# Second layer of an expert tile with the row tile as outer loop

## Chip, core and metric

One core of a Trainium2 chip runs the whole program. The metric is the device time of one execution in microseconds (us). A core's engines run their own instruction queues in order and meet through semaphores: TensorE (PE in the profile; its weight loads are the row PEld), VectorE (DVE), ScalarE (ACT), GpSimd (POOL), and SyncE (SP), which issues transfers.

## What is computed

A block of a transformer on 8 sequences of 512 rows of 256 numbers: a modulated mixer, and behind it a mixture of experts, on which the change bears. Each row goes to the two best of 8 experts, and the two outputs are added with their weights:

```python
    logits = jnp.einsum('bsd,ed->bse', tgt, Wr) + br
    top_v, top_i = jax.lax.top_k(logits, 2)
    top_w = jax.nn.softmax(top_v, axis=-1)
    router_w = jnp.sum(jax.nn.one_hot(top_i, 8) * top_w[..., None], axis=-2)
    h = jax.nn.relu(jnp.einsum('bsd,efd->bsef', tgt, W1) + b1)
    o = jnp.einsum('bsef,edf->bsed', h, W2) + b2
    tgt2 = jnp.einsum('bsed,bse->bsd', o, router_w)
    return _layer_norm(tgt + tgt2, gamma, beta)
```

Here 256 numbers go up to 1024 hidden ones and back to 256 in each expert.

## The kernel before

The mixer and the router run first, until about 320 us. The router scatters each row into the lists of its two experts. The lists are then worked off in tiles of T = 256 rows, which are TS = 2 row tiles of 128 (index j); 36 tiles in this input, the first three before the lists are complete. A matrix is held as two f16 halves (high and low), so that each product is three matmuls: `three()`, L294 to L300. Work on tile g, whose number is a register in the loops:

- SyncE loads the rows (`load_rows`, L443) and, once `meta_used` tells that the old ones were read, their weights and numbers (`load_meta`, L447).
- TensorE runs `layer1(g)` (48 matmuls of 256 columns, L1885 to L1893), `turn_m(g + 1)` (four transposes of the next tile, L1875) and `layer2(g)` (48 matmuls, L1895 to L1908). `layer2` goes over KF = 8 chunks c of the hidden layer, and for each over the two row tiles j, which gather in banks 4 and 5. It waits once for the y_w of the tile before (the banks are then free), and at each chunk for `hm_lo`, which comes once per pair of chunks. At its end one increment of `y_ps` tells that both row tiles are complete.
- ScalarE applies bias and relu (`hidden`, L923), and VectorE makes the two halves of a pair of chunks: a cast (L1411) and a subtraction (L1413), four times per tile. Then both turn to the next tile's transposed rows (L915, L1404).
- At the first tile of an expert both also split the weights of the expert after the next (ACT L838, DVE L1300) before VectorE comes to `weighted_rows`.
- VectorE weights the result, `weighted_rows(g)`, L1416 to L1423: y_w = bank x weight + b2w, one operation per row tile.
- GpSimd, before that, prepares the weights of the tile in `tile_weights` (small steps L639, L642, L645; then b2w at L648, 128x512 numbers), waits in `rows_free` for the scatters of the tile before, and in `tile_add` copies the row numbers (L658), waits for both y_w and scatters the two row tiles by an indirect transfer that adds into the sum (L662).

`yw_done` counts y_w operations and starts at 1. `wait_alone` (L325) is a wait followed by an empty instruction. After the last tile the sums are read back, normalised and stored (756 to 798 us).

Of the kernel before, what the change touches and what calls it, by code (L numbers as in the profile page):

```python
# [42 lines left out]
def adaln_kernel(nc, x, in_wT, convT, conv_b, ln_g, ln_b, fcT, fc_b, cproj, cproj_b, outT,  # L43
                 WrT, br, W1T, b1, W2T, b2, gamma, beta, cT, wmod, out):
    NB, SEQ, D = x.shape
    INNER = outT.shape[0]
    NE, _, FF = W1T.shape
    TAPS = convT.shape[1] // (INNER // 2)
    G = P // 2
    KD, KI, KF, SUB = D // P, INNER // P, FF // P, SEQ // P  # L50
# [3 lines left out]
    TS = T // P  # L54
# [15 lines left out]
    with ExitStack() as ctx:  # L70
# [3 lines left out]
        def sem(name):  # L74
            return ctx.enter_context(nc.semaphore(name))
# [181 lines left out]
        S = {n: sem(n) for n in names}  # L257
# [36 lines left out]
        def three(pe, ps, stat, mov, first, last, lo_first=False):  # L294

            sh, sl = stat
            mh, ml = mov
            pe.matmul(ps, sh, mh, start=first, stop=False)  # L298
            pe.matmul(ps, sh, ml, start=False, stop=False)  # L299
            return pe.matmul(ps, sl, mh, start=False, stop=last)  # L300
# [24 lines left out]
        def wait_alone(eng, semaphore, value):  # L325

            eng.wait_ge(semaphore, value)
            eng.nop().then_inc(S["wait_passed"], 1)
# [165 lines left out]
        def _(pool):  # L494
# [161 lines left out]
            def tile_add(g, rows):  # L656

                pool.tensor_copy(idcur[:, :], rows[:, :, 0]).then_inc(S["meta_used"], 1)  # L658
                pool.wait_ge(S["meta_used"], g + 2)
                wait_alone(pool, S["yw_done"], g * TS + TS + 1)  # L660
                for j in range(TS):
                    pool.indirect_dma_start(  # L662
                        out=moe_acc, out_offset=bass.IndirectOffsetOnAxis(ap=idcur[:, j:j + 1], axis=0),
                        in_=y_w[:, j, :], in_offset=None, compute_op=ALU.add).then_inc(S["acc_added"], 16)
# [5 lines left out]
            def early_add(g):  # L670
                tile_add(g, meta_all[:, g, :, :])
# [23 lines left out]
            def expert(e, first, n):  # L695
                if e == 1:
                    keep_x1_last()
                with pool.Fori(0, n) as t:
                    g = pool.snap(first + t)
                    wait_alone(pool, S["meta_loaded"], (g + 1) * 16)  # L700
                    tile_weights(e, g, meta)
                    rows_free(g)
                    tile_add(g, meta)
# [22 lines left out]
        def _(act):  # L726
# [106 lines left out]
            def w_split(e, quarters=range(WQ)):  # L833

                act.wait_ge(W_LOADED[e % 2], (e // 2 + 1) * 32)
                for q in quarters:
                    c = slice(q * (WE // WQ), (q + 1) * (WE // WQ))
                    act.activation(split_of[e % 3][:, 0, c], stage_of[e % 2][:, c], ACT.Copy, scale=WS)\  # L838
                        .then_inc(S["w_conv"], 1)

            def w_next(e):

                if e == 1:
                    act.wait_ge(S["u_ps"], NB * KD)
                else:
                    act.wait_ge(S["w_ready"], (e - 1) * WQ)
                load_w(act, e)
# [64 lines left out]
            def xmT_hi(g):  # L912
                act.wait_ge(S["xmT_ps"], g + 2)
                ps = bank[7] if isinstance(g, int) and g == 0 else bank[6]
                act.activation(xmT[:, 0, :, :].rearrange("p k t -> p (k t)"), ps[:, :], ACT.Copy)\  # L915
                    .then_inc(S["xmT_hi"], 1)

            def hidden(e, g, c):
                if c % 2 == 0:
                    if c == 0:  # L920
                        act.wait_ge(S["hm_lo"], g * (KF // 2) + 1)
                    act.wait_ge(S["l1_ps"], g * (KF // 2) + c // 2 + 1)
                act.activation(hf[:, c, :], bank[c // 2][:, (c % 2) * T:(c % 2 + 1) * T], ACT.Relu,  # L923
                               bias=b1c[:, e * KF + c:e * KF + c + 1], scale=1 / WS)\
                    .then_inc(S["hf_done"], 1)
# [30 lines left out]
            def expert(e, first, n):  # L956
                with act.Fori(0, n) as t:
                    g = act.snap(first + t)
                    for c in range(KF):
                        hidden(e, g, c)  # L960
                    xmT_hi(g + 1)
                    if e + 2 < NE:

                        with act.If(t == 0):
                            act.wait_ge(S["y_ps"], first + 1)
                            w_split(e + 2)
                            if e + 4 < NE:
                                w_next(e + 4)

            experts(act, expert)  # L970


# [21 lines left out]
        def _(dve):  # L994
# [421 lines left out]
            def weighted_rows(g):  # L1416
                dve.wait_ge(S["b2w_done"], g + 1)
                dve.wait_ge(S["rows_added"], g + 1)
                dve.wait_ge(S["y_ps"], g + 2)
                for j in range(TS):  # L1420
                    dve.scalar_tensor_tensor(out=y_w[:, j, :], in0=bank[4 + j][:, 0:D],  # L1421
                                             scalar=wcur[:, j:j + 1], in1=b2w[:, j, :],
                                             op0=ALU.mult, op1=ALU.add).then_inc(S["yw_done"], 1)  # L1423
# [35 lines left out]
            chain_x1_last()  # L1459
            h2_last(b)  # L1460
            weighted_rows(0)
            h2T_lo(b)
            top2(b)
# [30 lines left out]

            w_split(1, range(WQ // 2))
            weighted_rows(1)
            for q in range(KF // 2):
                hidden(2, q)
            w_split(1, range(WQ // 2, WQ))
            xmT_lo(EARLY)  # L1500
            weighted_rows(2)

            def expert(e, first, n):
# [54 lines left out]
        def _(pe):  # L1558
# [295 lines left out]
            for s in range(2):  # L1854
                for m in range(KD):
                    o = (s * KD + m) * NB
                    for k in range(KD):
                        w = k * 6 * D + s * D + m * P
                        mm = pe.matmul(bank[4][:, o:o + NB], wmod_f[:, w:w + P], silu_c[:, k * NB:(k + 1) * NB],
                                       start=(k == 0), stop=(k == KD - 1))  # L1860
# [34 lines left out]
            def layer2(e, g):  # L1895

                def w2(hl, c):
                    o = KD * FF + c * D
                    return split_of[e % 3][:, hl, o:o + D]

                pe.wait_ge(S["yw_done"], g * TS + 1)
                for c in range(KF):
                    pe.wait_ge(S["hm_lo"], g * (KF // 2) + c // 2 + 2)
                    for j in range(TS):
                        mm = three(pe, bank[4 + j][:, 0:D],
                                   (hm[:, 0, c, j * P:(j + 1) * P], hm[:, 1, c, j * P:(j + 1) * P]),
                                   (w2(0, c), w2(1, c)), c == 0, c == KF - 1)
                mm.then_inc(S["y_ps"], 1)  # L1908

            pe.nop().then_inc(S["y_ps"], 1)  # L1910
            pe.nop().then_inc(S["xmT_ps"], 1)
            run(pe, body)
            spread_rstd(NB - 1)
# [7 lines left out]
            ranks(NB - 2)  # L1921
            out_proj(NB - 1, 3, False)
            layer2(0, 0)
            turn_h2(NB - 1)
            logits(NB - 1)
# [3 lines left out]
            layer1(0, 1)  # L1929
            turn_m(2)  # L1930
            layer2(0, 1)
            layer1(0, 2)
            layer2(0, 2)
            pe.wait_ge(S["tables_ready"], 1)
            turn_m(EARLY)
# [54 lines left out]
```

## Time and profile before

| | us |
|---|---|
| runs shown | 801.23, 800.13, 797.22; median 800.13 |
| profiled execution | 799.83, its span 798.1 |
| TensorE busy | 706.5 (89%) |
| VectorE, ScalarE, GpSimd busy | 550.9, 351.2, 417.5 |
| expert tiles, without mixer | about 330 to 756 |
| after the last matmul | 754 to 798 |

All times within the execution are counted from the start of its span. TensorE's busy time is that of overlapping matmuls, so a stretch at 100% says that there was no idle time in it. The engine's clock has two levels, and 1.00 in the column PEclk is the higher (2.4 GHz).

### The profile page before, as it was taken

To read this page: it belongs to the slowest core of one execution; us is meant where nothing else is said; L and a number is where in the kernel's file an instruction comes from. 1 tells how busy PE (TensorE), PEld (TensorE's weight loads), DVE (VectorE), ACT (ScalarE), POOL (GpSimd) and SP (SyncE) were. 2 spreads that over 40 slices of the span, in tenths; PEclk is the share of its full clock that TensorE was granted. 3 is DMA by queue.
4 is the path that set the end of the run, shared out by engine and by line. 5 is a ranking of instruction groups with operands and counts; after the bars stand their busy time and mean duration, and the time that the engine had idled before them with its cause. 6 is when DMAs were issued, how large, how long until landed. Compare 5 with 4: busy or idle time off the path is not lost.

```text
span 798.1 us, 18303 instructions
## 1 busy us (share of the span) xinstructions
PE 706.5 (89%) x6366; PEld 546.1 (68%) x6366; DVE 550.9 (69%) x1279; ACT 351.2 (44%) x694; POOL 417.5 (52%) x517
## 2 busy tenths in 40 slices
PE   4999999999998998869889999999999999999800
PEld 3466566665646564748768899988999898899700
DVE  6895687878786878877677555577655557655467
ACT  4444646454545453315444333345333335333245
POOL 1255247465564646575464565556555556555513
PEclk9999999999999999979999999999999999999955
DMA  8215072332322232538666333235332233332388
GB/s 293 79 54 164 1 228 78 123 115 85 105 87 74 89 100 88 193 94 285 188 190 188 53 53 51 49 51 144 53 53 47 47 51 41 55 53 47 86 256 178
DMA packets 72126, 85.13 MB, mean 107 GB/s; under 512 B 16248, under 2 KB 61576, under 8 KB 71952
## 3 DMA queue, kind: packets, MB, share of 16 engines
q1 hardware_dynamic: 45888, 44.12, 17.7%
q0 software_dynamic: 15600, 25.18, 16.7%
q10 hardware_dynamic: 10592, 15.25, 5.9%
q8 instruction: 26, 0.43, 0.2%
q14 instruction: 20, 0.16, 0.1%
HBM read 50.83 MB, written 33.69 MB: 106 GB/s over the span
## 4 chain that ended last, share of the span: by engine, by line
PE 50%; DVE 22%; issue 10%; ACT 8%; DMA 4%; POOL 3%; ACTq 1%; DVEq 1%; SPq 0%; POOLq 0%
PE bank L298 15%; PE bank L299 15%; PE bank L300 15%; DVE r_sb L1101 2%; DMA moe_sum<-y_w,idcur 2%; PE bank L1875 2%; DVE weight_pool L1300 2%; DMA xm<-expert_lists 1%; POOL x L552 1%; DVE newton L1044 1%; DVE fin_st L1520 1%; DVE front_pool L1300 1%; DVE rT L1106 1%; DVE sq L1411 1%; DVE newton L1042 1%
## 5 line engine op out<-in xcount | busy, mean ns | idle before, releaser
L923 ACT ACTIVATE r_sb<-bank,b1c 128x256 f32<-128x256 f32 x288 | 119.3, 473 | 226.6 <-PE bank L300 221.3
L662 POOL DMA_INDIRECT moe_sum<-y_w,idcur x72 | 118.9, 1651 | 159.8 <-DVE y_w L1421 132.3
L298 PE MATMUL bank<-xmT,weight_pool 128*128 128x256 f16 x400 | 110.1, 275 | 2.7 <-DVE xmT L1404 2.2
L298 PE MATMUL bank<-weight_pool,sq 128*128 128x256 f16 x400 | 109.8, 274 | 2.8 <-DVE sq L1413 2.7
L299 PE MATMUL bank<-xmT,weight_pool 128*128 128x256 f16 x400 | 110.1, 275 | 0.0
L300 PE MATMUL bank<-xmT,weight_pool 128*128 128x256 f16 x400 | 110.1, 275 | 0.0
L299 PE MATMUL bank<-weight_pool,sq 128*128 128x256 f16 x400 | 109.8, 274 | 0.0
L300 PE MATMUL bank<-weight_pool,sq 128*128 128x256 f16 x400 | 109.8, 274 | 0.0
L1413 DVE TENSOR_TENSOR sq<-r_sb,sq 128x512 f16<-128x512 f32 x144 | 103.0, 715 | 5.0
L1411 DVE CAST sq<-r_sb 128x512 f16<-128x512 f32 x144 | 66.1, 459 | 57.0 <-ACT r_sb L923 54.4
L1421 DVE SCALAR_TENSOR_TENSOR y_w<-bank,wcur,b2w 128x256 f32<-128x256 f32 x72 | 31.4, 477 | 83.7 <-PE bank L300 78.9
L579 POOL DMA_INDIRECT expert_lists<-h2x,slot_u x56 | 58.2, 1039 | 26.2 <-issue 17.6
L298 PE MATMUL bank<-xT,mixer_w 128*128 128x512 f16 x128 | 49.5, 387 | 3.0 <-DVE xT L1089 2.9
L298 PE MATMUL bank<-front_pool,sq 128*128 128x256 f16 x176 | 48.0, 273 | 2.4 <-DVE sq L1413 2.4
L299 PE MATMUL bank<-xT,mixer_w 128*128 128x512 f16 x128 | 49.5, 387 | 0.0
L300 PE MATMUL bank<-xT,mixer_w 128*128 128x512 f16 x128 | 49.1, 384 | 0.0
L298 PE MATMUL bank<-xmT,front_pool 128*128 128x256 f16 x176 | 48.0, 273 | 0.0
L299 PE MATMUL bank<-front_pool,sq 128*128 128x256 f16 x176 | 48.0, 273 | 0.0
L300 PE MATMUL bank<-front_pool,sq 128*128 128x256 f16 x176 | 48.0, 273 | 0.0
L299 PE MATMUL bank<-xmT,front_pool 128*128 128x256 f16 x176 | 48.0, 273 | 0.0
L300 PE MATMUL bank<-xmT,front_pool 128*128 128x256 f16 x176 | 48.0, 273 | 0.0
L552 POOL TENSOR_TENSOR x<-tmp,front_pool 128x256 f32<-128x256 f32 x28 | 20.8, 747 | 51.2 <-DVE tmp L1129 51.2
(269 smaller groups left out, 1803.1 us busy)
## 6 DMA issues: line engine op xcount, KB each, us to landing
xm<-expert_lists SPq DMA_DIRECT2D x37, 256.0 KB, 3.0
front_pool<-in_x SPq DMA_DIRECT2D x16, 512.0 KB, 3.7
mixer_w<-in_W1T ACTq DMA_DIRECT2D x4, 1024.0 KB, 4.9
mixer_w<-in_W2T ACTq DMA_DIRECT2D x4, 1024.0 KB, 8.1
out_x<-tmp POOLq DMA_DIRECT2D x7, 512.0 KB, 3.7
moe_sum<-h2x SPq DMA_DIRECT2D x7, 512.0 KB, 4.4
weight_pool<-in_W1T ACTq DMA_DIRECT2D x3, 1024.0 KB, 5.8
weight_pool<-in_W2T ACTq DMA_DIRECT2D x3, 1024.0 KB, 9.7
```

Of the source, the lines that this page charges most:

```text
L298: pe.matmul(ps, sh, mh, start=first, stop=False)
L299: pe.matmul(ps, sh, ml, start=False, stop=False)
L300: return pe.matmul(ps, sl, mh, start=False, stop=last)
L552: pool.tensor_tensor(x1[:, j, :], tmp[:, j, :], xr[:, j, :], ALU.add).then_inc(S["x1_done"], 1)
L579: pool.indirect_dma_start(out=gathered, out_offset=bass.IndirectOffsetOnAxis(ap=slot_u[:, k, j:j + 1], axis=0), in_=rows[:, j, :], in_offs ...
L662: pool.indirect_dma_start(out=moe_acc, out_offset=bass.IndirectOffsetOnAxis(ap=idcur[:, j:j + 1], axis=0), in_=y_w[:, j, :], in_offset=Non ...
L923: act.activation(hf[:, c, :], bank[c // 2][:, (c % 2) * T:(c % 2 + 1) * T], ACT.Relu, bias=b1c[:, e * KF + c:e * KF + c + 1], scale=1 / WS)\
L1101: dve.scalar_tensor_tensor(out=r_sb[:, c, :], in0=bank[4 + c][:, :], scalar=cb16[:, c:c + 1], in1=gate_sb[:, c, :], op0=ALU.add, op1=ALU.m ...
L1300: dve.scalar_tensor_tensor(out=split_of[e % 3][:, 1, c], in0=stage_of[e % 2][:, c], scalar=WS, in1=split_of[e % 3][:, 0, c], op0=ALU.mult, ...
L1411: dve.tensor_copy(hm[:, 0, 2 * q:2 * q + 2, :], pair).then_inc(S["hm_hi"], 1)
L1413: dve.tensor_tensor(hm[:, 1, 2 * q:2 * q + 2, :], pair, hm[:, 0, 2 * q:2 * q + 2, :], ALU.subtract).then_inc(S["hm_lo"], 1)
L1421: dve.scalar_tensor_tensor(out=y_w[:, j, :], in0=bank[4 + j][:, 0:D], scalar=wcur[:, j:j + 1], in1=b2w[:, j, :], op0=ALU.mult, op1=ALU.add ...
```

## The change

`layer2` has the row tile as its outer loop. The 24 matmuls of row tile 0 come first, then the 24 of row tile 1. The waits for `hm_lo` stand in row tile 0 alone. The wait for the banks is now one per row tile. `y_ps` is raised once per row tile, VectorE waits for each row tile's own, and GpSimd waits for each row tile's y_w before its scatter. ScalarE's threshold for `y_ps` and its starting value follow the new count.

```diff
@@ GpSimd, tile_add
-                wait_alone(pool, S["yw_done"], g * TS + TS + 1)
                 for j in range(TS):
+                    wait_alone(pool, S["yw_done"], g * TS + j + 2)
                     pool.indirect_dma_start(
@@ ScalarE, expert
-                            act.wait_ge(S["y_ps"], first + 1)
+                            act.wait_ge(S["y_ps"], (first + 1) * TS)
@@ VectorE, weighted_rows
-                dve.wait_ge(S["y_ps"], g + 2)
                 for j in range(TS):
+                    dve.wait_ge(S["y_ps"], (g + 1) * TS + j + 1)
                     dve.scalar_tensor_tensor(out=y_w[:, j, :], in0=bank[4 + j][:, 0:D],
@@ TensorE, layer2
-                pe.wait_ge(S["yw_done"], g * TS + 1)
-                for c in range(KF):
-                    pe.wait_ge(S["hm_lo"], g * (KF // 2) + c // 2 + 2)
-                    for j in range(TS):
+                for j in range(TS):
+                    pe.wait_ge(S["yw_done"], max(g * TS + j, 1) if isinstance(g, int) else g * TS + j)
+                    for c in range(KF):
+                        if j == 0:
+                            pe.wait_ge(S["hm_lo"], g * (KF // 2) + c // 2 + 2)
                         mm = three(pe, bank[4 + j][:, 0:D],
...
-                mm.then_inc(S["y_ps"], 1)
+                    mm.then_inc(S["y_ps"], 1)
```

On TensorE the start of `layer2` in an expert's loop stood so before. Of each chunk row tile 0 and row tile 1 follow each other, so a wait for `hm_lo` comes every six matmuls (three for each j):

```order
L298 MATMUL bank<-weight_pool,sq 128x256 [waits hm_lo]
L299 MATMUL bank<-weight_pool,sq 128x256
L300 MATMUL bank<-weight_pool,sq 128x256
L298 MATMUL bank<-weight_pool,sq 128x256
L299 MATMUL bank<-weight_pool,sq 128x256
L300 MATMUL bank<-weight_pool,sq 128x256
L298 MATMUL bank<-weight_pool,sq 128x256 [waits hm_lo]
```

The same place now, with row tile 0 alone:

```order
L298 MATMUL bank<-weight_pool,sq 128x256 [waits hm_lo]
L299 MATMUL bank<-weight_pool,sq 128x256
L300 MATMUL bank<-weight_pool,sq 128x256
L298 MATMUL bank<-weight_pool,sq 128x256 [waits hm_lo]
L299 MATMUL bank<-weight_pool,sq 128x256
L300 MATMUL bank<-weight_pool,sq 128x256
L1905 REGISTER_ALU
```

The next wait for `hm_lo` now comes after three matmuls, so a pair of chunks (two waits) is used up after 6 matmuls and not after 12.

On GpSimd the end of a tile in an expert's loop, before (-) and now (+). L658 copies the row numbers, L662 scatters a row tile:

```order
 L658 CAST idcur<-meta 128x2 [waits acc_added]
 L659 REGISTER_ALU
-L327 REGISTER_ALU [waits meta_used]
-L662 DMA moe_sum<-y_w,idcur 4352x256 [waits yw_done]
-L662 DMA moe_sum<-y_w,idcur 4352x256
+L662 DMA moe_sum<-y_w,idcur 4352x256 [waits meta_used,yw_done]
+L327 REGISTER_ALU
+L662 DMA moe_sum<-y_w,idcur 4352x256 [waits yw_done]
```

Each scatter now has a wait for its own y_w; the order of the work on the queue, with the next tile's L639 to L648 behind the second scatter, is the same.

## Rows read from the trace of the kernel before

**Rows 1.** Sums by stretch: stretch, its length, busy time (count) of each engine, clock, DMA.

```profile
385.00:415.00 30.00, 25.90 (x220) 21.84 (x219) 24.73 (x30) 15.04 (x26) 15.71 (x18) 0.94 0.60 170
...
440.00:530.00 90.00, 89.82 (x822) 80.54 (x821) 49.53 (x92) 32.13 (x76) 51.11 (x59) 1.00 0.32 52
```

**Rows 2.** Groups of y_w, 440 to 530 and 560 to 754 us: busy, mean | idle before, releaser.

```profile
L1421 DVE SCALAR_TENSOR_TENSOR y_w<-bank,wcur,b2w 128x256 f32<-128x256 f32 x16 | 7.0, 478 | 25.6 <-PE bank L300 25.6
...
L1421 DVE SCALAR_TENSOR_TENSOR y_w<-bank,wcur,b2w 128x256 f32<-128x256 f32 x36 | 15.7, 478 | 50.2 <-PE bank L300 50.2
```

**Rows 3.** TensorE in order of time (start, duration): layer 1, layer 2, next layer 1.

```profile
601.10 0.10 PEld L298 LDWEIGHTS bank<-xmT,weight_pool 128*128 128x128 f16 x1
...
606.78 0.10 PEld L298 LDWEIGHTS bank<-weight_pool,sq 128*128 128x128 f16 x1
...
606.89 0.27 PE L298 MATMUL bank<-weight_pool,sq 128*128 128x256 f16 x1
...
612.02 0.10 PEld L298 LDWEIGHTS bank<-xmT,weight_pool 128*128 128x128 f16 x1
```

**Rows 4.** VectorE's instructions in order of time, the same tile: [idle before <-releaser].

```profile
601.51 0.87 DVE L1421 SCALAR_TENSOR_TENSOR y_w<-bank,wcur,b2w 128x256 f32<-128x256 f32 x2 [3.15 <-PE bank L300]
...
604.12 0.69 DVE L1413 TENSOR_TENSOR sq<-r_sb,sq 128x512 f16<-128x512 f32 x1
604.90 0.43 DVE L1411 CAST sq<-r_sb 128x512 f16<-128x512 f32 x1
605.36 0.69 DVE L1413 TENSOR_TENSOR sq<-r_sb,sq 128x512 f16<-128x512 f32 x1
606.22 0.43 DVE L1411 CAST sq<-r_sb 128x512 f16<-128x512 f32 x1 [0.16 <-ACT r_sb L923]
...
607.98 0.69 DVE L1413 TENSOR_TENSOR sq<-r_sb,sq 128x512 f16<-128x512 f32 x1
608.59 0.68 DVE L1404 TENSOR_TENSOR xmT<-bank,xmT 128x512 f16<-128x512 f32 x1
```

**Rows 5.** GpSimd's instructions in order of time, the same tile.

```profile
603.22 1.64 POOL L662 DMA_INDIRECT moe_sum<-y_w,idcur  x1 [4.15 <-DVE y_w L1421]
605.16 1.60 POOL L662 DMA_INDIRECT moe_sum<-y_w,idcur  x1 [0.30 <-issue]
606.84 0.61 POOL L639 TENSOR_SCALAR w_first<-meta 128x2 f32<-128x2 f32 x1
...
608.08 0.65 POOL L645 TENSOR_TENSOR wcur<-w_first,meta 128x2 f32<-128x2 f32 x1
608.81 1.04 POOL L648 TENSOR_TENSOR b2w<-b2r,wcur 128x512 f32<-128x512 f32 x1
```

**Rows 6.** Two places where VectorE and GpSimd meet, in order of time.

```profile
401.62 3.30 DVE L1411 CAST sq<-r_sb 128x512 f16<-128x512 f32 x1
...
401.88 3.61 POOL L596 TENSOR_TENSOR x<-x,be_row 128x256 f32<-128x256 f32 x4
...
420.86 1.10 POOL L648 TENSOR_TENSOR b2w<-b2r,wcur 128x512 f32<-128x512 f32 x1
...
421.09 1.41 DVE L1413 TENSOR_TENSOR sq<-r_sb,sq 128x512 f16<-128x512 f32 x1
```

**Rows 7.** The tile behind a weight split: subtractions, first weight load of layer 2.

```profile
540.26 0.69 DVE L1413 TENSOR_TENSOR sq<-r_sb,sq 128x512 f16<-128x512 f32 x1
...
541.00 0.10 PEld L298 LDWEIGHTS bank<-weight_pool,sq 128*128 128x128 f16 x1 [0.35 <-DVE sq L1413]
...
543.47 0.69 DVE L1413 TENSOR_TENSOR sq<-r_sb,sq 128x512 f16<-128x512 f32 x1
```

**Rows 8.** The last tile's end: y_w on VectorE, scatters on GpSimd.

```profile
754.48 0.88 DVE L1421 SCALAR_TENSOR_TENSOR y_w<-bank,wcur,b2w 128x256 f32<-128x256 f32 x2 [3.11 <-PE bank L300]
...
756.18 1.64 POOL L662 DMA_INDIRECT moe_sum<-y_w,idcur  x1 [4.38 <-DVE y_w L1421]
758.12 1.57 POOL L662 DMA_INDIRECT moe_sum<-y_w,idcur  x1 [0.30 <-issue]
```

More of the change, by code:

```diff
@@ L1907, in layer2 @@
                                    (w2(0, c), w2(1, c)), c == 0, c == KF - 1)
-                mm.then_inc(S["y_ps"], 1)
-            pe.nop().then_inc(S["y_ps"], 1)
+                    mm.then_inc(S["y_ps"], 1)
+            pe.nop().then_inc(S["y_ps"], TS)
             pe.nop().then_inc(S["xmT_ps"], 1)
```

## The prediction

> **What bounds the kernel now.** I read the sums by stage first. From 440 to 530 us, with eight expert tiles in it, TensorE is busy 89.82 of 90.00 us at a granted clock of 1.00, while VectorE has 49.5 and GpSimd 51.1 us of work [rows 1]. So in the steady part nothing but TensorE's stream sets the time, and a change can only lose there, unless it shortens that stream; this one keeps all 96 matmuls of a tile. Next I took one tile apart. I count from the first weight load of its layer 1 (601.10 = 0). Layer 2 begins at 5.68, the next tile at 10.92, so layer 2's 48 matmuls take 5.24 us, 0.109 us each [rows 3]. VectorE's rows [rows 4] are the two y_w operations of the tile before (0.41 to 1.28), then the four pairs of chunks, each a cast L1411 (0.43) and a subtraction L1413 (0.69), 1.3 us apart because ScalarE feeds them so: subtractions at 3.02, 4.26 and on to the last at 6.88, done at 7.57. GpSimd's rows [rows 5] are the two scatters at 2.12 and 4.06, three small steps, and b2w (L648) from 7.71 to 8.75, after the last subtraction. That slot is the point of this prediction.
>
> **The wait for the hidden layer.** Layer 2 waits for each pair as it comes to it. Before, it uses 12 matmuls per pair and wants the last pair at 5.68 + 36 x 0.109 = 9.60, two microseconds after it is there. With row tile 0 first it uses 6 per pair and wants it at 5.68 + 18 x 0.109 = 7.64. A subtraction's end frees a weight load 0.05 us later: 540.26 + 0.69 = 540.95, load at 541.00 [rows 7]. So the last pair is usable at 7.62: it fits by 0.02 us, and by some 0.13 if one counts that a load runs 0.11 us ahead of its matmul (606.78 and 606.89 [rows 3]). The wait itself costs nothing in a steady tile, but its cover of two microseconds is gone. Whatever delays VectorE's pairs from now on is paid by TensorE.
>
> **The scatter, and what follows it on GpSimd's queue.** The y_w of row tile 0 and its scatter move into the second half of layer 2, where VectorE idles (3.15 us before each y_w) and GpSimd too (4.15 us before the first scatter) [rows 4, 5]. What is left after the last matmul is one y_w (0.41 to 0.89) and one scatter. From y_w's end to the scatter there are 0.84 us (602.38 to 603.22), then 1.6 us: it runs from 1.73 to 3.35, where the second one of before ran until 5.66. Its transfers land that much sooner too, which finds room (the DMA engines are at 0.32 of their time in the steady part [rows 1]) and frees rows_added earlier, on which nobody waits there. GpSimd's queue then goes straight on with the next tile's weights, now 2.3 us sooner, in the middle of VectorE's pairs. The small steps are held up there as they are now: L645 at 608.08 ended at 608.73, just behind the subtraction that ended at 608.67 [rows 4, 5]. So L639 at 3.43 ends behind the subtraction of pair 0 at 3.79, L642 behind the cast of pair 1 at 4.28, L645 behind its subtraction at 5.00, and b2w starts at about 5.08. The cast of pair 2 is due at 5.12.
>
> These two engines block each other. A subtraction that began at 421.09, while b2w ran from 420.86 to 421.96, took 1.41 us instead of 0.69 and ended 0.54 after b2w; a cast beside L596's four operations took 3.30 us instead of 0.43 [rows 6]. b2w's present slot is free of that, because the only operation beside it, L1404 (which reads PSUM), keeps its 0.68 us [rows 4, 5]. In the new slot the cast of pair 2 waits until 6.12 and ends at 6.40 (its 0.43 less the 0.15 that the blocked row saved), its subtraction ends at 7.12, and pair 3, back to back, at 8.19. TensorE loads for pair 3 at 8.24 instead of 7.64: 0.60 us, or 0.49 if the load's lead of 0.11 absorbs its part. I take **0.55 us per steady tile**. The place matters little: if the cast wins the gap of 0.04 us, the subtraction behind it is met instead, and pair 3 comes at about 8.06; only if b2w slips into the gap before pair 1's subtraction does the slack of 0.15 us per pair bring the loss down to about 0.15. These are my bounds: 0.15 and, with b2w and two small steps in the way, 0.75.
>
> The Trainium skill (SBUF — State Buffer, "SBUF: two separate sides") says that VectorE and GpSimd share one pair of ports as an exclusive lock: whoever starts first holds it for the whole instruction and the other blocks fully. By that the blocked operation would still need its whole 0.69 us after b2w, 0.15 more per tile than the row shows, and the sum below would be 816 instead of 812; I go by the row.
>
> How many tiles? Between 440 and 530 us there are 16 y_w operations (8 tiles) whose idle time is ended by TensorE alone; between 560 and 754 us there are 36 (18 tiles) with 50.2 us before them, which is 16 times 3.15 [rows 2]; the other two follow a weight split on VectorE and their GpSimd work comes late anyway. 24 tiles are sure, two more beside the splits are likely; I take 25: 25 x 0.55 = **+13.75 us** (3.75 to 18.75).
>
> **Tiles behind a weight split.** Where VectorE works off a split before y_w, its next pairs come late, back to back. In the tile at 541.00 the last subtraction ends at 544.16, 3.16 after the first load [rows 7]; before, that was needed at 3.92, now at 1.97. The tile ends at 3.16 + 0.05 + 30 x 0.109 = 6.48 instead of 5.24. About 0.5 of these 1.24 us TensorE would have lost already in the tile ahead, whose stall the late pairs hide: **+0.7**. The tiles from 385 us on, behind the first splits, are of this kind too, but there TensorE idles 4.1 of 30 us for other reasons [rows 1] (splits, transfers of rows), and the longer layer 2 mostly takes the place of that idle time; the scatter of row tile 0 also starts one y_w (0.4 us) earlier on that path. I take **+0.2**, between -1 and +2.
>
> **The end.** Before, the last scatter starts 758.12 - 754.48 = 3.64 us after the first y_w can start [rows 8]. Now it starts after one y_w (0.48) and the 0.82 from 755.36 to 756.18, so 1.30 after the last matmul allows it: **-2.3 us**. The transfers behind it keep their order.
>
> **Edits with no cost.** ScalarE's and VectorE's thresholds count two per tile instead of one and mean the same point. VectorE's second wait has only the next tile's pairs behind it, which need layer 1 first. TensorE's second wait, for the other y_w of the tile before, is over long before. GpSimd's second wait holds up only what follows the second scatter. 24 matmuls in a row into one bank should keep 0.109 us, as layer 1's do with no bank change for six.
>
> **The sum.** 799.83 (the profiled execution, 798.1 span and 1.7 around it; the median shown is 800.13, 0.3 more) + 13.75 + 0.7 + 0.2 - 2.3 = **812.2 us**.
>
> **Rivals.** (1) *No collision counts*: b2w still lands outside the pairs, since the scatter's preparation or a later wait keeps it back, or VectorE always gets in first and makes up the time. Then only -2.3, +0.7, +0.2 and a few tenths from the 0.02 us margin remain: 798 to 801. Against it: to be harmless b2w must start after 6.88 or so; nothing in the rows holds it for 1.8 us. (2) *The short wait alone*: no collision, but each of 36 tiles loses 0.1 to 0.2 us because a wait that is over 0.02 us ahead of need drains TensorE's queue: +3.6 to +7.2, 802 to 806. For it: the margin; against it: the load 0.05 us after its release, and the lead of 0.11 us. (3) *Faster*: the pairs hold, and the earlier scatters also end the waits for row transfers in the transitions. The end gives 2.3, TensorE's idle time from 385 to 415 us gives 2 of its 4.1 us: 795.5. It decides if b2w gets clear of VectorE and no late pair stalls row tile 0; the tile at 541.00 speaks against that. (4) *The change doesn't do what it says*: behind a split, y_w of both row tiles comes after layer 2's end, and nothing is scattered early. That holds for some eight of 36 tiles, not for the steady ones.
>
> **How the numbers follow.** The forecast has 0.66 (805 to 818), the first rival 0.19, the second 0.08, the third 0.05, and 0.02 is left for worse, as a lower granted clock after more stalls. Half a per cent, 4 us, is about what a measurement of this kernel can tell from no change, so 796.1 to 804.1 counts as the same: 0.05 faster, 0.24 the same (the first rival and part of the second), 0.71 slower. The range must reach to the first rival: 798.0 to 817.5 leaves out about 0.06 below and 0.07 above.
>
> **What the new profile would show.** Per steady tile the first loads of layer 1 stand some 11.45 us apart, not 10.92; in row tile 0 a weight load waits for L1413; L648 starts before the last L1413 of its tile, and a cast or subtraction beside it takes 1.0 to 1.4 us; the last scatter starts 1.3 us after the last matmul's y_w could. If L1411 and L1413 keep 0.43 and 0.69 us throughout, the collision is wrong and the time is near 799. If the loads wait without such rows, it is the second rival. If the granted clock falls below 1.00 between 440 and 750 us, all sums are too low.

## The result, and the profile after

| | us |
|---|---|
| before, 6 runs | 797.22 to 801.23, median 797.75 |
| changed kernel, 6 runs | 810.32 to 812.07, median 811.37 |
| ratio | 1.0153, 95% interval 1.0132 to 1.0173 |
| profiled executions | 799.83 before (span 798.1), 811.92 now (span 810.2) |

The change costs 1.5% by this ratio; the two medians alone give 1.0171, inside its interval. The forecast was 812.2. First, the same two stretches as in [rows 1], of the changed kernel (stretch, its length, busy time and count of TensorE, its weight loads, VectorE, ScalarE, GpSimd, then clock, DMA share, GB/s):

```profile
385.00:415.00 30.00, 25.96 (x231) 21.89 (x230) 24.65 (x31) 15.03 (x26) 16.72 (x18) 1.00 0.63 180
...
440.00:530.00 90.00, 87.89 (x787) 75.74 (x786) 54.49 (x88) 29.88 (x70) 49.79 (x57) 1.00 0.31 50
```

In the steady stretch TensorE now has 2.1 us without work, where it had 0.2, and fewer matmuls (787 records against 822). VectorE's busy time rose from 49.53 to 54.49 us although it did fewer instructions (88 against 92). The clock is still 1.00 there, so it is no part of this stretch's loss. From 385 to 415 us it was 0.94 before, a mean over both levels, and is 1.00 now, so that stretch ran at different clocks.

One steady tile of TensorE, which answers to [rows 3]. The first and the last row are the first loads of layer 1 of two tiles, the second is the first load of layer 2, and between them stand the loads that waited:

```profile
609.20 0.10 PEld L298 LDWEIGHTS bank<-xmT,weight_pool 128*128 128x128 f16 x1
...
614.88 0.10 PEld L298 LDWEIGHTS bank<-weight_pool,sq 128*128 128x128 f16 x1
...
616.39 0.10 PEld L298 LDWEIGHTS bank<-weight_pool,sq 128*128 128x128 f16 x1 [0.21 <-DVE sq L1413]
...
617.45 0.10 PEld L298 LDWEIGHTS bank<-weight_pool,sq 128*128 128x128 f16 x1 [0.51 <-DVE sq L1413]
...
620.63 0.10 PEld L298 LDWEIGHTS bank<-xmT,weight_pool 128*128 128x128 f16 x1
```

The tile is 620.63 - 609.20 = 11.43 us long instead of 10.92. Layer 1 is as before (5.68). Row tile 0 waits twice, for pair 2 and for pair 3; the idle times add up to 0.72, and each stall hides 0.11 of it, the lead of a load on its matmul: 0.50, the loss of the tile.

Who kept the pairs back is read by laying VectorE's rows beside GpSimd's. VectorE first, as in [rows 4]:

```profile
609.51 0.48 DVE L1421 SCALAR_TENSOR_TENSOR y_w<-bank,wcur,b2w 128x256 f32<-128x256 f32 x1 [2.14 <-PE bank L300]
...
613.46 0.69 DVE L1413 TENSOR_TENSOR sq<-r_sb,sq 128x512 f16<-128x512 f32 x1
614.31 1.30 DVE L1411 CAST sq<-r_sb 128x512 f16<-128x512 f32 x1 [0.16 <-ACT r_sb L923]
615.64 0.69 DVE L1413 TENSOR_TENSOR sq<-r_sb,sq 128x512 f16<-128x512 f32 x1
616.25 0.42 DVE L1411 CAST sq<-r_sb 128x512 f16<-128x512 f32 x1
616.71 0.69 DVE L1413 TENSOR_TENSOR sq<-r_sb,sq 128x512 f16<-128x512 f32 x1
...
618.32 0.48 DVE L1421 SCALAR_TENSOR_TENSOR y_w<-bank,wcur,b2w 128x256 f32<-128x256 f32 x1 [0.32 <-PE bank L300]
```

And GpSimd, as in [rows 5]:

```profile
610.80 1.56 POOL L662 DMA_INDIRECT moe_sum<-y_w,idcur  x1 [0.96 <-DVE y_w L1421]
612.43 0.55 POOL L639 TENSOR_SCALAR w_first<-meta 128x2 f32<-128x2 f32 x1
613.06 0.42 POOL L642 TENSOR_TENSOR w_first<-w_first,meta 128x2 f32<-128x2 f32 x1
613.56 0.65 POOL L645 TENSOR_TENSOR wcur<-w_first,meta 128x2 f32<-128x2 f32 x1
614.29 1.04 POOL L648 TENSOR_TENSOR b2w<-b2r,wcur 128x512 f32<-128x512 f32 x1
```

b2w starts 0.02 us ahead of the cast of pair 2 and runs until 615.33. The cast takes 1.30 us instead of 0.43 and ends at 615.61; pair 3 follows back to back and is done at 617.40, 0.05 ahead of the load that waited for it. Over the whole execution the casts and the subtractions are (busy, mean ns | idle before):

```profile
L1411 DVE CAST sq<-r_sb 128x512 f16<-128x512 f32 x144 | 86.2, 599 | 67.4 <-ACT r_sb L923 64.5
...
L1413 DVE TENSOR_TENSOR sq<-r_sb,sq 128x512 f16<-128x512 f32 x144 | 104.3, 724 | 5.0
```

To see where the 12.1 us of the spans went, I cut both traces at the first weight load of layer 1 of each tile and compared the stages:

| stage | before | after | difference |
|---|---|---|---|
| to tile 1 | 357.11 | 357.05 | -0.06 |
| tiles 1 to 7 (splits of weights on VectorE and ScalarE, late rows) | 90.44 | 91.81 | +1.37 |
| tiles 16 to 18 (split) | 33.41 | 34.54 | +1.13 |
| tiles 8 to 15 and 19 to 35 (24 steady, one behind a split) | 273.11 | 285.38 | +12.27 |
| from the last matmul | 44.06 | 41.45 | -2.61 |

Some matmul records are missing, so single stages are good to about 0.1 us, and each column is one execution. 12.27 / 24 = 0.51 per steady tile. Of the +1.13, tile 16 has 0.66, tile 17 0.47 and tile 18 nothing.

Behind a split the loads of row tile 0 wait too. In the tile that answers to [rows 7], tile 16, whose layer 2 begins at 546.04:

```profile
546.90 0.10 PEld L298 LDWEIGHTS bank<-weight_pool,sq 128*128 128x128 f16 x1 [0.21 <-DVE sq L1413]
...
547.97 0.10 PEld L298 LDWEIGHTS bank<-weight_pool,sq 128*128 128x128 f16 x1 [0.52 <-DVE sq L1413]
...
549.05 0.10 PEld L298 LDWEIGHTS bank<-weight_pool,sq 128*128 128x128 f16 x1 [0.54 <-DVE sq L1413]
```

Its first load of layer 2, which waited 0.35 us before, no longer waits. In tile 17, whose first load is at 552.40, b2w meets a cast as in a steady tile:

```profile
558.72 1.30 DVE L1411 CAST sq<-r_sb 128x512 f16<-128x512 f32 x1 [0.15 <-ACT r_sb L923]
...
558.70 1.04 POOL L648 TENSOR_TENSOR b2w<-b2r,wcur 128x512 f32<-128x512 f32 x1
```

At the end, the last scatter starts 770.36 - 769.08 = 1.28 us after the last matmul lets VectorE go, where it was 3.64 [rows 8]:

```profile
769.08 0.48 DVE L1421 SCALAR_TENSOR_TENSOR y_w<-bank,wcur,b2w 128x256 f32<-128x256 f32 x1 [2.14 <-PE bank L300]
...
770.36 1.56 POOL L662 DMA_INDIRECT moe_sum<-y_w,idcur  x1 [0.98 <-DVE y_w L1421]
```

### The profile page after: what moved, and what is told of

It is laid out like the page before. It is cut to its first block, busy times and chain, and to the rows that moved or that the text cites. A ratio compares the mean times of both kernels' runs of the same rounds, so it can differ in the third digit from the quotient of the medians.

```text
span 810.2 us, 18438 instructions
## 1 busy us (share of the span) xinstructions
PE 713.4 (88%) x6366; PEld 539.5 (67%) x6366; DVE 571.4 (71%) x1279; ACT 350.7 (43%) x694; POOL 422.3 (52%) x517
## 4 chain that ended last, share of the span: by engine, by line
PE 43%; DVE 27%; issue 12%; ACT 9%; POOL 4%; DMA 3%; DVEq 1%; ACTq 1%; POOLq 0%; SPq 0%
PE bank L298 13%; PE bank L300 12%; PE bank L299 12%; DVE sq L1411 6%; DVE sq L1413 3%; ACT r_sb L923 2%; DVE r_sb L1101 2%; POOL x L552 1%; PE bank L1619 1%; DMA moe_sum<-y_w,idcur 1%; DVE fin_st L1520 1%; DVE weight_pool L1300 1%; DVE newton L1044 1%; POOL h2x L602 1%; DVE front_pool L1300 1%
## 5 line engine op out<-in xcount | busy, mean ns | idle before, releaser
L662 POOL DMA_INDIRECT moe_sum<-y_w,idcur x72 | 117.9, 1638 | 168.8 <-DVE y_w L1421 148.4
L1411 DVE CAST sq<-r_sb 128x512 f16<-128x512 f32 x144 | 86.2, 599 | 67.4 <-ACT r_sb L923 64.5
L1421 DVE SCALAR_TENSOR_TENSOR y_w<-bank,wcur,b2w 128x256 f32<-128x256 f32 x72 | 33.8, 481 | 66.7 <-PE bank L300 59.4
L298 PEld LDWEIGHTS bank<-weight_pool,sq 128*128 128x128 f16 x400 | 39.0, 97 | 23.3 <-DVE sq L1413 19.1
```

The lines of the kernel that those rows point to most:

```text
L662: pool.indirect_dma_start(out=moe_acc, out_offset=bass.IndirectOffsetOnAxis(ap=idcur[:, j:j + 1], axis=0), in_=y_w[:, j, :], in_offset=Non ...
L1411: dve.tensor_copy(hm[:, 0, 2 * q:2 * q + 2, :], pair).then_inc(S["hm_hi"], 1)
```

## The experiments

The theory: b2w, which moved forward with GpSimd's queue, meets a cast of VectorE, and layer 2 no longer has the slack to hide it. Rivals: the short wait costs the time by itself, or the early scatter does. All edits are to the changed kernel unless another is named. Each ratio is to the kernel before, run beside the experiment: median 799.17 over 30 runs for e1 to e4, 798.59 over 23 for e5 to e7. The part up to tile 1 differs by up to 3.5 us between the profiled executions (354.6 to 358.1), so the stages of one execution each are compared beside the totals.

**e1_pe_only: the order of the matmuls alone.** VectorE and GpSimd wait again for both row tiles.

```diff
@@ tile_add
+                wait_alone(pool, S["yw_done"], g * TS + TS + 1)
                 for j in range(TS):
-                    wait_alone(pool, S["yw_done"], g * TS + j + 2)
@@ weighted_rows
+                dve.wait_ge(S["y_ps"], (g + 1) * TS + TS)
                 for j in range(TS):
-                    dve.wait_ge(S["y_ps"], (g + 1) * TS + j + 1)
```

> Only TensorE's order and its per-row-tile count change; VectorE weights both row tiles after the last matmul and GpSimd scatters both after both y_w, as before. Theory (b2w meets VectorE's pairs because GpSimd's queue runs 2.6 us sooner): GpSimd is back at its old times, casts L1411 keep 0.43 us, the steady tile is back at 10.92 us, the end is as before; only the tiles behind weight splits lose something in row tile 0, 1 to 2 us together: 798.5 to 800.5 us. Rival (the short cover of the wait for the hidden layer alone costs the 0.5 us per tile, whatever GpSimd does): steady tile 11.4 us, about 812 to 814 us.

Measured: 801.30, ratio 1.0026 (1.0011 to 1.0042). Three loads of TensorE (layer 1, layer 2, the next layer 1) and GpSimd's b2w:

```profile
604.02 0.10 PEld L298 LDWEIGHTS bank<-xmT,weight_pool 128*128 128x128 f16 x1
...
609.70 0.10 PEld L298 LDWEIGHTS bank<-weight_pool,sq 128*128 128x128 f16 x1
...
614.94 0.10 PEld L298 LDWEIGHTS bank<-xmT,weight_pool 128*128 128x128 f16 x1
```

```profile
611.73 1.04 POOL L648 TENSOR_TENSOR b2w<-b2r,wcur 128x512 f32<-128x512 f32 x1
```

With b2w at 7.71 us of the tile, its old place, the tile is 10.92 long and no load of it waits. The margin of 0.02 us holds: the short wait by itself costs a steady tile nothing. The total is 0.8 us above what was expected, and the stages say where: tiles 1 to 7 take 1.42 us longer than before and 16 to 18 1.13, and the end is 0.30 shorter. The tile behind the split shows the loss:

```profile
542.78 0.10 PEld L298 LDWEIGHTS bank<-weight_pool,sq 128*128 128x128 f16 x1 [0.34 <-DVE sq L1413]
...
543.85 0.10 PEld L298 LDWEIGHTS bank<-weight_pool,sq 128*128 128x128 f16 x1 [0.52 <-DVE sq L1413]
...
544.91 0.10 PEld L298 LDWEIGHTS bank<-weight_pool,sq 128*128 128x128 f16 x1 [0.51 <-DVE sq L1413]
...
546.00 0.10 PEld L298 LDWEIGHTS bank<-weight_pool,sq 128*128 128x128 f16 x1 [0.53 <-DVE sq L1413]
```

Where VectorE delivers pairs back to back, 1.07 us each, TensorE uses one up in 6 x 0.109 = 0.65 us and waits for every one of them. So the order of the matmuls alone costs about 2.5 us in these ten tiles. In tiles 16 to 18 the changed kernel has the same sum by chance: here tile 16 loses 1.24 and tile 17 wins 0.11, there they lose 0.66 and 0.47.

**e2_b2w_late: b2w held back** until the last pair of the hidden layer is made.

```diff
@@ tile_weights
                 pool.wait_ge(S["wcur_done"], g + 1)
+                if not isinstance(g, int):
+                    wait_alone(pool, S["hm_lo"], g * (KF // 2) + KF // 2 + 1)
                 pool.tensor_tensor(b2w[:, :, :], b2r[:, e:e + 1, :].to_broadcast([P, TS, D]),
```

> The changed kernel with one wait more: in the experts' loops GpSimd begins b2w only when VectorE's last pair of the tile is done (hm_lo). Theory: no cast or subtraction of a steady tile is held up, the steady tile is 10.92 us, the end keeps its gain of about 2.3 us: 796 to 798.5 us, so some 13 to 14 us under the changed kernel. y_w of row tile 0 has b2w 0.1 us or less ahead of it and may slip by 0.1 us, which nobody waits for. Rival (short cover alone): 811 us, as without the wait.

Measured: 799.41, ratio 0.9990 (0.9975 to 1.0006). The casts from 440 to 530 us, and b2w:

```profile
L1413 DVE CAST sq<-r_sb 128x512 f16<-128x512 f32 x34 | 14.8, 436 | 18.9 <-ACT r_sb L925 18.0
```

```profile
611.59 1.04 POOL L650 TENSOR_TENSOR b2w<-b2r,wcur 128x512 f32<-128x512 f32 x1 [2.75 <-DVE sq L1415]
```

One wait on GpSimd, with all the early scatters kept, takes the casts back to 0.44 us and the tile to 10.92. That clears the scatters and convicts b2w's place. The total is about 1 us above the expectation, because the tiles behind splits keep their loss (tiles 1 to 7 +1.70, 16 to 18 +0.82) and eat the 2.78 us won at the end.

**e3_b2w_half and e5_b2w_twice: the length of b2w.** In the loops, half of its columns, or the whole of it made twice:

```diff
@@ e3, tile_weights
+                n = D if isinstance(g, int) else D // 2
-                pool.tensor_tensor(b2w[:, :, :], b2r[:, e:e + 1, :].to_broadcast([P, TS, D]),
+                pool.tensor_tensor(b2w[:, :, 0:n], b2r[:, e:e + 1, 0:n].to_broadcast([P, TS, n]),
...
@@ e5, tile_weights
+                if not isinstance(g, int):
+                    pool.tensor_tensor(spare[:, :, :], b2r[:, e:e + 1, :].to_broadcast([P, TS, D]),
+                                       wcur[:, :].unsqueeze(2).to_broadcast([P, TS, D]), ALU.mult)
                 pool.tensor_tensor(b2w[:, :, :], b2r[:, e:e + 1, :].to_broadcast([P, TS, D]),
```

> The changed kernel with b2w on half its columns in the experts' loops (the other half keeps the values of an earlier tile, so the output's bias is not the reference's). Theory: the loss follows b2w's length. It takes 0.6 to 0.75 us instead of 1.04, pair 3 comes 0.3 to 0.44 us sooner, a steady tile loses 0.07 to 0.2 us instead of 0.51: 800 to 805 us. Rival (short cover alone, or the order of the matmuls): 811 us.

> The changed kernel with the suspected cost doubled: in the experts' loops GpSimd makes b2w twice, first into a spare buffer. Theory: the second one waits for the cast of pair 2 (to 6.40 us of the tile), holds up its subtraction to 7.85, and pair 3 is done at 8.9 instead of 8.19: a steady tile loses 1.1 to 1.3 us instead of 0.51, 24 tiles some 17 us more: 826 to 831 us. Rival (GpSimd's work beside the pairs does not matter): 811 us.

Measured: half, 799.29, ratio 0.9989 (0.9974 to 1.0005), steady tile 11.01; twice, 829.37, ratio 1.0381 (1.0366 to 1.0397), steady tile 12.15. Groups of the half one from 440 to 530 us, then a place of the other on VectorE and on GpSimd:

```profile
L1412 DVE CAST sq<-r_sb 128x512 f16<-128x512 f32 x33 | 17.5, 530 | 16.1 <-ACT r_sb L924 15.2
...
L649 POOL TENSOR_TENSOR b2w<-b2r,wcur 128x256 f32<-128x256 f32 x8 | 4.9, 612 | 0.6
```

```profile
477.71 1.30 DVE L1415 CAST sq<-r_sb 128x512 f16<-128x512 f32 x1 [0.16 <-ACT r_sb L927]
479.04 1.41 DVE L1417 TENSOR_TENSOR sq<-r_sb,sq 128x512 f16<-128x512 f32 x1
...
477.69 1.04 POOL L650 TENSOR_TENSOR spare<-b2r,wcur 128x512 f32<-128x512 f32 x1
478.69 1.21 POOL L652 TENSOR_TENSOR b2w<-b2r,wcur 128x512 f32<-128x512 f32 x1
```

0.61, 1.04 and 1.04 + 1.21 us of GpSimd's work in that place cost a tile 0.09, 0.51 and 1.23 us. The loss follows the length, less about half a microsecond for each operation that blocks (0.52, 0.53 and 1.02 in all). In the second case GpSimd's next operation begins at 478.69, while the cast still runs, and so comes ahead of the subtraction, which follows the cast by 0.03 us and is held up too. The total of the half one lies 0.7 below its expectation: tiles 1 to 7 and 16 to 18 lost 0.85 and 0.55 us where the changed kernel loses 1.37 and 1.13.

**e6_before_one_scatter: the collision without the new order.** The kernel before, with one scatter per tile left out, so that GpSimd's queue comes free as early.

```diff
@@ tile_add, kernel before
                         in_=y_w[:, j, :], in_offset=None, compute_op=ALU.add).then_inc(S["acc_added"], 16)
+                    if not isinstance(g, int):
+                        break
```

> The kernel before, without the scatter of row tile 1 in the experts' loops (half of the experts' output is left out). GpSimd's queue gets to b2w some 1.9 us sooner, with the old order of matmuls. Theory: b2w meets the pairs as in the changed kernel (casts or subtractions of 1.0 to 1.4 us, pair 3 some 0.6 us late), but layer 2 wants the last pair after 36 matmuls, so the steady tile stays at 10.92 us; the end is 1.9 us shorter: 795 to 797 us. Rival (b2w beside the pairs costs by itself, whatever the order of the matmuls): 24 tiles lose 0.5 us: 807 to 809 us.

Measured: 798.29, ratio 0.9985 (0.9973 to 0.9998). The sums from 440 to 530 us, and the subtractions in them:

```profile
440.00:530.00 90.00, 90.00 (x826) 80.89 (x825) 55.37 (x93) 32.39 (x76) 39.44 (x53) 1.00 0.23 40
...
L1415 DVE TENSOR_TENSOR sq<-r_sb,sq 128x512 f16<-128x512 f32 x34 | 28.5, 839 | 1.2
```

b2w meets a subtraction here and not the cast. The subtractions are stretched from 0.69 to 0.84 us in the mean, VectorE is as busy as in the changed kernel, and TensorE is busy 90.00 of 90.00 us: 12 matmuls per pair cover it. So neither the new order (e1) nor the collision (here) costs a steady tile anything alone; only the two together do. The total is 1.3 us above the expectation: the end won 1.4 us and not 1.9, the part ahead of the tiles was 1.0 longer, and tiles 16 to 18 took 0.5 more.

**e4_pair_both and e7_half_both: the early scatter with cover.** The first H chunks for both row tiles, then row tile 0 to its end, then row tile 1. H is 2 in e4 and 4 in e7. TensorE waits once for the banks, as before the change; VectorE's and GpSimd's part of the change stays.

```diff
@@ layer2
-                for j in range(TS):
-                    pe.wait_ge(S["yw_done"], max(g * TS + j, 1) if isinstance(g, int) else g * TS + j)
-                    for c in range(KF):
-                        if j == 0:
...
+                pe.wait_ge(S["yw_done"], g * TS + 1)
+                order = [(c, j) for c in range(2) for j in range(TS)] + [(c, j) for j in range(TS) for c in range(2, KF)]
+                for c, j in order:
+                    if j == 0:
```

> The changed kernel, but the first pair of chunks is worked off for both row tiles (12 matmuls), and only the other three row tile by row tile (18 and 18). The last pair is wanted after 24 matmuls, not 18: at 8.30 us of the tile instead of 7.64, where it comes at 8.2. Theory: b2w still holds up the cast of pair 2 to 1.3 us as in the changed kernel, but TensorE has the cover for it; the steady tile is 10.92 to 10.97 us, the end keeps its gain: 795.5 to 798 us. Rival (short cover alone): the cover is again under 0.1 us, so 0.3 to 0.5 us are lost per tile: 806 to 812 us.

> As the kernel with the first pair for both row tiles, but with the first two pairs (24 matmuls) for both and the last two row tile by row tile (12 and 12); the last pair is wanted after 30 matmuls. Theory: steady tile 10.92 us with b2w in the pairs; behind weight splits the last pair (3.2 us after layer 2's start) is wanted at 3.28, so the 1.2 us that the changed kernel loses there are back; the end is gained in part, since the first scatter starts later and the second waits for it: 1.6 to 2.0 us instead of 2.6: 795 to 797.5 us. Rival (cover is not what counts behind the splits): as the kernel with one pair for both, plus 0.7 us.

Measured: e4 796.41, ratio 0.9951 (0.9934 to 0.9969); e7 796.63, ratio 0.9971 (0.9956 to 0.9986). Both beat the kernel before, and their intervals overlap. Sums from 440 to 530 us of e4, its casts there, and the collision, which is still there:

```profile
440.00:530.00 90.00, 90.00 (x826) 80.95 (x825) 56.09 (x92) 32.56 (x77) 53.83 (x62) 1.00 0.34 52
...
L1411 DVE CAST sq<-r_sb 128x512 f16<-128x512 f32 x34 | 20.6, 606 | 16.5 <-ACT r_sb L923 15.7
...
606.34 1.30 DVE L1411 CAST sq<-r_sb 128x512 f16<-128x512 f32 x1 [0.16 <-ACT r_sb L923]
...
606.32 1.04 POOL L648 TENSOR_TENSOR b2w<-b2r,wcur 128x512 f32<-128x512 f32 x1
```

Two chunks for both row tiles put six matmuls (0.65 us) ahead of the last pair's use, which is just more than the 0.50 lost. e4 keeps the whole gain at the end (-2.7) and 0.55 us of the loss in tiles 16 to 18. e7 takes that back too (33.30 us, no load of the tile behind the split waits for a pair) and gives up part of the end (-1.85), because the first scatter starts later and the second stands right behind it. In tiles 1 to 7 neither has the loss of the changed kernel (e4 -0.64, e7 -0.06). The two come out alike.

## Why the prediction was right, and where it was not

- **What bounds the kernel.** Held: the steady stretch could only lose, and it lost.
- **The short wait costs a steady tile nothing, its cover is gone.** Held, and shown apart by e1 (nothing lost without the collision) and e6, e4 and e7 (nothing lost with the cover). The second rival, the short wait alone at 802 to 806, is refuted.
- **b2w meets the cast of pair 2.** Held in its place: b2w was put at 5.08 and stands at 614.29 - 609.20 = 5.09; the cast's start was given as 5.12 and is 5.11; pair 3 was to be done at 8.19 and is at 8.20. The first rival (no collision) falls with it, the third (faster) too.
- **0.55 us per steady tile** was a little too much. The working gave 0.60, or 0.49 if the lead of a weight load counts; the lead counts, and 0.51 was measured. The 25th tile is tile 17 with 0.47. Together the 25 lost 12.74 us, where 13.75 was put.
- **The tile behind the split at 541.00** held: +0.7 was put for it, and tile 16 lost 0.66. Its cost of 1.24 us came in full in e1 (layer 2 took 6.56 us instead of 5.32), and the stall ahead hid 0.58 of it in the changed kernel: layer 2 took 552.40 - 546.04 = 6.36 us and not 6.56, and layer 1 with its wait 5.67 and not 6.05.
- **The first splits** were the term that was mis-sized: +0.2, with bounds of -1 and +2, against +1.37 in tiles 1 to 7. The step that failed is that idle time would mostly make room for the longer layer 2. Added up by first loads, layer 2 of the seven tiles took 47.06 us instead of 44.33, and layer 1 with its waits 44.74 instead of 46.11, so half of the growth found room. It goes with the order of the matmuls: e1, e2, e3 and e5, with the same order, show +1.42, +1.70, +0.85 and +2.1 there, and e6, e4 and e7, with the old order or more cover, -0.3, -0.64 and -0.06. How much each wait has in it was not separated; the clock differed too, and against e6, whose clock was 1.00 from 385 to 415 us as now, the loss would be 1.7.
- **The end** was put at -2.3 and is -2.6. The step itself came as worked out (1.28 us, 1.30 said), and 0.1 of the 0.3 is y_w, which starts sooner (below). Most of the rest lies behind the start of the last scatter (40.0 us to the end before, 39.9 now) and is not explained.

The misses nearly cancel: 1.0 too much for the 25 tiles, 1.1 too little behind the splits (0.9 put, 2.03 measured), 0.3 too little gained at the end. So the total is closer than the terms were, and that part is luck.

The Trainium skill (SBUF — State Buffer, "SBUF: two separate sides") says that a VectorE operation in a two-port mode or with two SBUF inputs (then only against a GpSimd operation that reads SBUF), and a GpSimd operation hold their shared ports as an exclusive lock, and the second fully blocks. This trace agrees in that the cast ends only after b2w does. The blocked operation does not need its whole time from there, as the 816 us supposed: the rows show 615.61 - 615.33 = 0.28 us for the cast, whose own time is 0.43, and 0.55 for the subtraction in e5, whose own time is 0.69. The measurement decides for the row, and the 0.51 us of the steady tile, where 0.15 more would show, agrees.

Left open: why the part ahead of the tiles differs by some microseconds between executions, which waits make up the loss in tiles 1 to 7, and whether an H between 2 and 4 would be better; none of these was tried.

## What to carry to other kernels

When a step is pulled forward on an in-order queue, everything behind it comes forward too: look up what it will run beside, also when nothing waits for it. A collision on a shared resource costs nothing as long as the bounding engine has other work, so reorder its work only as far as cover for its latest operand is left: here six matmuls ahead of the last pair turned a loss of 1.5% into a gain of 0.5% by the ratio, 0.35% by the medians. And size the irregular stages (here the tiles behind splits) as carefully as the steady one, by the tile's own rows; idle time nearby is no proof of room.

## What the runs showed that I had not expected

- y_w starts 0.10 us sooner after the last matmul wherever the row tile is the outer loop: 0.31 us after the next tile's first weight load (609.20 to 609.51), where it was 0.41 (601.10 to 601.51). In these kernels the waits for b2w and the scatters stand on an instruction of their own ahead of y_w, and y_w waits for TensorE alone. e1 has it too; it was not tried by itself.
- In e5 a GpSimd operation that begins while VectorE's cast still runs comes ahead of the subtraction only 0.03 us behind the cast (479.01 to 479.04), so back-to-back work on VectorE did not keep it out.
